# A decoder layer on one core: ranks summed ahead of plain transposes in the final sum, a row-place step two half slots later, and expert tiles that start without a wait

## The chip, the cores and the metric

The kernel is one program on one core of a Trainium2 chip. The metric is the device time of one execution in microseconds; the time before is the median of three runs. Engines are named as in the profile: PE (TensorE), DVE (VectorE, "Vector" below), ACT (ScalarE, "Scalar"), POOL (GpSimd), SP (SyncE, which issues most DMAs).

## What is computed

A pre-norm decoder layer on x of 16 x 128 tokens of 256 features, all in float32:

```
x = x + attention(layernorm(x))          # 32 heads, latent queries (192) and keys (64), rotary part of 64, causal softmax
x = x + wkv(layernorm(x), ctx)           # recurrence over 128 steps with running maxima
h = layernorm(x)
probs = softmax(h @ Wr);  weights, selected = top_k(probs, 2)      # 8 experts, F = 176
moe    = sum over the 2 chosen experts of weight * (silu(h @ Wg) * (h @ Wu)) @ Wd
shared = sigmoid(h @ Wsg) * (silu(h @ Sg) * (h @ Su)) @ Sd         # F = 704
x = x + moe + shared
```

## The kernel before

x lies feature-major in SBUF: 128 partitions by `KT` = 2 tiles by 2048 tokens. Attention goes over four chunks of 512 tokens. The recurrence and the router go over eight waves of 256 tokens (`NW`). A wave is cut into numbered parts (0 to 20), and a table for each engine says in which slot it does which part. Six waves run beside the attention. The last two (w = 6 and 7, `LATE_WAVES` on) run beside the shared FFN.

The shared FFN is 24 tiles t (four chunks of six column tiles); each has an even half slot h = 2t and an odd one, 48 half slots in all. On PE an even half does `gate_and_up(t)` (12 matmuls: hh,wfh, hl,wfh and hh,wfl) and an odd one `down(t - 2)` (six: acth,wfh and the like). Scalar does the Silu of a tile in its even half and, one tile later, rounds the product to `acth`; Vector multiplies gate and up in the odd half (the act_s rows, called the mix below); POOL takes the rest `actl` in the next even half. Between them each engine does the wave parts that `PE_HALF`, `DVE_HALF`, `ACT_HALF` and `POOL_HALF` give for h - 12 (w - 6), so wave 7 follows wave 6 by twelve halves, and pieces of the expert weights are split into a high and a low part (the eg and ed rows).

The parts that matter here: part 15 on Vector is `choose` (softmax, ranks, top 2, counts); part 17 transposes the rows and Scalar copies them to `hrow`; part 18 is four small matmuls on PE (picked and counts rows) that count tokens per expert, and on Vector `row_places`, six small operations (L1028 to L1039) that turn the counts into places and end with `meta_set`; for w = 7 `expert_tables` follows in the same part (L1058 to L1074, the table tabi, `table_set`). Parts 19 and 20 on POOL scatter the rows to `hs` in DRAM by four indirect DMAs. `GATES_AT` says after which half slot PE spreads the sigmoid gates of a chunk over the tokens (`spread_gates`, the ident,sig rows) and Scalar copies them; all of this shares one PSUM bank, so gates 2 wait for `meta_set` of wave 6 and gates 3 for `table_set`. `take_shared(c)` on Vector multiplies the shared sum of a chunk by its gates and adds it to x (L1143, L1145), which frees PE's banks for `down` of the next chunk (`z_added`).

Then come `NT` = 39 expert tiles of 128 rows, a four-deep pipeline: SP reads a tile of rows by the table, PE transposes it (L1802), Scalar rounds it to `hTh` (L1390), Vector takes the rest `hTl` (L1178 to L1181), PE multiplies by the expert's gate and up weights, Scalar and Vector make `acts`, PE transposes them, multiplies by the down weights, Scalar weighs the rows and POOL scatters them to `ys`, one rank after the other. Before the first tile PE waits for all of `z_added`.

The final sum: SP reads `ys` back into `ysr`, for each chunk of 512 tokens and each of the two ranks 512 KB (L587); PE turns them feature-major and adds the ranks by multiplying each 128x128 block by the identity and accumulating the two in PSUM; Vector adds the two banks of a chunk to x (L1197); SP stores the chunk (L591). PE's lines are told apart by operands, since L1414 is a helper that issues every matmul.

## Time and profile before

| | |
|---|---|
| median of 3 runs | 1068.12 us (1066.74 to 1068.66) |
| the profiled execution | 1062.47 us |
| its span, first to last instruction | 1060.7 us |
| mean granted PE clock | 0.942 of full speed |
| PE / DVE / POOL / ACT busy | 89% / 65% / 53% / 47% |
| PE's share of the chain that ended last | 49% |
| DMA | 130.97 MB, mean 123 GB/s |

A busy share is taken over the whole span and says little of one stage. The stages touched here lie in the last fifth: the waves beside the shared FFN (about 820 to 928 us), the expert tiles (to about 1030) and the final sum (to the end). For them one reads the instructions in order of time, each with the idle time of its engine just before it and what ended it.

### The profile page before, as it was taken

The numbers are of one execution on the slowest core, as the hardware profiler recorded it, in microseconds if no ns is written. First come the engines' busy times: TensorE is split into PE (matmuls) and PEld (weight loads), VectorE is DVE, ScalarE is ACT, GpSimd is POOL, SyncE is SP. The second block draws the span as 40 slices with busy tenths as digits, with TensorE's granted clock in tenths as the row PEclk, the third lists the DMA queues.
The fourth block names the chain that finished last, engine by engine and source line by source line (L and its number), as shares of the span: only waits on it lengthen the run. The fifth ranks groups of instructions, "written<-read, shape, count | busy, mean of one in ns | idle before, by whom it ended". The sixth has DMA issues, their size and how long they took to land.

```text
span 1060.7 us, 17532 instructions
## 1 busy us (share of the span) xinstructions
PE 941.0 (89%) x5345; PEld 716.8 (68%) x5345; DVE 688.8 (65%) x1428; ACT 497.7 (47%) x1691; POOL 562.0 (53%) x533
## 2 busy tenths in 40 slices
PE   5999699999998988998997899898868979979976
PEld 3668567767776766766765676675646757778876
DVE  1155656666679778769779677888736687345541
ACT  1312255555554554554554555554646544335540
POOL 1102544545556686667577577666538674314440
PEclk8987799999998999998999999999999989979998
DMA  9994156565543443352333353351203221123327
GB/s 286 267 265 147 43 153 217 182 184 176 145 123 85 115 144 86 105 159 80 95 113 98 105 169 95 107 152 46 65 23 90 65 61 54 36 71 101 117 75 238
DMA packets 79354, 130.97 MB, mean 123 GB/s; under 512 B 10624, under 2 KB 47936, under 8 KB 79264
## 3 DMA queue, kind: packets, MB, share of 16 engines
q1 hardware_dynamic: 62800, 82.76, 28.0%
q0 software_dynamic: 16464, 47.10, 14.1%
q8 instruction: 46, 0.75, 0.3%
q14 instruction: 44, 0.36, 0.1%
HBM read 71.98 MB, written 41.06 MB: 107 GB/s over the span
## 4 chain that ended last, share of the span: by engine, by line
PE 49%; DVE 15%; POOL 15%; issue 11%; ACT 4%; DMA 4%; SPq 0%; DVEq 0%; POOLq 0%; ACTq 0%
PE ps L1414 45%; POOL qa L642 5%; DMA qs<-qt 3%; PE ps L1532 2%; POOL p L647 2%; DVE qt L855 2%; DVE nmax L861 2%; ACT p L1263 2%; DVE qa L852 1%; DVE ps L1095 1%; POOL e2b L668 1%; DVE oTl L873 1%; PE ps L1802 1%; PE ps L1824 1%; DVE bb L964 1%
## 5 line engine op out<-in xcount | busy, mean ns | idle before, releaser
L647 POOL TENSOR_TENSOR p<-p,pinv 128x512 f32<-128x512 f32 x128 | 133.0, 1039 | 201.6 <-DVE pinv L868 201.3
L1263 ACT ACTIVATE p<-ps,nmax 128x128 f32<-128x128 f32 x512 | 180.8, 367 | 114.8 <-DVE nmax L861 112.7
L642 POOL TENSOR_TENSOR qa<-qa,qs 128x512 f32<-128x512 f32 x128 | 163.4, 1277 | 49.0 <-DMA qs<-qt 48.4
L1414 PEld LDWEIGHTS ps<-ka,qa 128*128 128x128 f32 x1024 | 139.7, 198 | 3.6
L1414 PE MATMUL ps<-ka,qa 128*128 128x128 f32 x1024 | 138.3, 279 | 0.0
L1277 ACT ACTIVATE oTh<-ps 128x256 fp32r<-128x256 f32 x128 | 49.1, 384 | 187.3 <-PE ps L1414 187.3
L1414 PE MATMUL ps<-qn1h,mw 128*128 128x512 f32 x256 | 116.5, 455 | 10.0 <-DVE mw L775 7.0
L852 DVE TENSOR_TENSOR qa<-ps,rope 128x512 f32<-128x512 f32 x128 | 87.2, 681 | 53.4 <-PE ps L1414 52.9
L1414 PE MATMUL ps<-pT,ckv 128*64 128x256 f32 x512 | 85.0, 411 | 32.1 <-ACT pT L1270 31.9
L1263 ACT ACTIVATION_READ_ACCUMULATOR p<-ps,nmax 128x1 f32 x512 | 105.0, 205 | 0.0
L1414 PE MATMUL ps<-oTh,wo 128*128 128x512 f32 x256 | 98.9, 427 | 1.7 <-DVE oTl L873 0.9
L861 DVE TENSOR_REDUCE nmax<-ps 128x4 f32<-128x512 f32 x128 | 88.5, 691 | 5.7 <-PE ps L1414 1.9
L855 DVE TENSOR_TENSOR qt<-ps,rope 64x512 f32<-64x512 f32 x128 | 88.9, 694 | 4.5 <-DMA qs<-qt 0.5
L1532 PEld LDWEIGHTS ps<-ident,p 128*128 128x128 f32 x512 | 60.2, 143 | 34.6 <-issue 23.8
L1414 PE MATMUL ps<-qn,mw 128*128 128x512 f32 x256 | 83.3, 408 | 0.0
L1532 PE MATMUL ps<-ident,p 128*128 128x128 f32 x512 | 82.7, 286 | 0.0
L1270 ACT ACTIVATE pT<-ps 128x512 f32<-128x512 f32 x128 | 77.7, 607 | 5.2 <-PE ps L1532 4.7
L761 POOL DMA_INDIRECT ys<-yrow,row_at x39 | 38.0, 973 | 67.9 <-ACT yrow L1406 67.1
L873 DVE TENSOR_TENSOR oTl<-ps,oTh 128x256 fp32r<-128x256 f32 x128 | 54.4, 425 | 30.1 <-ACT oTh L1277 26.6
L1414 PEld LDWEIGHTS ps<-oTh,wo 128*128 128x128 f32 x256 | 48.8, 191 | 35.3 <-issue 23.8
L1414 PEld LDWEIGHTS ps<-qn1h,mw 128*128 128x128 f32 x256 | 51.1, 200 | 21.2 <-DVE mw L775 8.4
L1414 PEld LDWEIGHTS ps<-pT,ckv 128*64 128x64 f32 x512 | 25.6, 136 | 50.6 <-ACT pT L1270 38.3
(231 smaller groups left out, 2010.6 us busy)
## 6 DMA issues: line engine op xcount, KB each, us to landing
mw<-mws POOLq DMA_DIRECT2D x24, 1024.0 KB, 5.5
hs<-hrow SPq DMA_DIRECT2D x64, 258.0 KB, 8.5
qs<-qt SPq DMA_DIRECT2D x256, 64.0 KB
wo<-wos POOLq DMA_DIRECT2D x24, 512.0 KB, 4.1
mws<-mw SPq DMA_DIRECT2D x8, 1024.0 KB, 8.1
raw_m<-in_head SPq DMA_DIRECT2D x8, 896.0 KB, 6.2
raw_v<-in_head SPq DMA_DIRECT2D x8, 640.0 KB, 5.8
rows<-hs SPq DMA_DIRECT2D x39, 129.0 KB, 2.1
```

The lines of the kernel that those rows point to most:

```text
L642: pool.tensor_tensor(query, query, qs[:, job % 2, :], ALU.subtract).then_inc(q_set, 1)
L647: pool.tensor_tensor(p[:, n % 3, :, :], p[:, n % 3, :, :], pinv[:, n % 3, :].unsqueeze(2).to_broadcast([128, HG, S]), ALU.mult).then_inc(s ...
L761: pool.indirect_dma_start(ys_d, bass.IndirectOffsetOnAxis(row_at[:, i % META:i % META + 1], 0), yrow[:, i % YR, :], None, bounds_check=TOP ...
L852: dve.tensor_tensor(by_b(qa[:, par, job % HG, :]), by_b(query_bank(job)), over_b(rope[:, 0, :]), ALU.mult).then_inc(qcos_set, 1)
L855: dve.tensor_tensor(by_b(qt[KVLR:, job % 2, :]), by_b(query_bank(job)[KVLR:, :]), over_b(rope[KVLR:, 1, :]), ALU.mult).then_inc(qt_set, 1)
L861: dve.tensor_reduce(nmax[:, n % 2, :], bank(S_BANK + n % 2).rearrange("p (h k) -> p h k", h=HG), AX.X, ALU.max, negate=True).then_inc(max_ ...
L873: dve.tensor_tensor(oTl[:, par, :, b * S:b * S + S], bank(PV_BANK)[:, 0:NP * S].rearrange("p (a s) -> p a s", a=NP), f32(oTh[:, par, :, b ...
L1263: last = act.activation(p[:, n % 3, hd, :], bank(S_BANK + n % 2)[:, hd * S:hd * S + S], ACT.Exp, bias=nmax[:, n % 2, hd:hd + 1], accum_out ...
L1270: act.activation(pT[:, n % 2, :, :].rearrange("p h q -> p (h q)"), bank(PT_BANK), ACT.Copy).then_inc(pT_set, 1)
L1277: act.activation(oTh[:, par, :, b * S:b * S + S], bank(PV_BANK)[:, 0:NP * S].rearrange("p (a s) -> p a s", a=NP), ACT.Copy).then_inc(oTh_s ...
L1414: return pe.matmul(out, lhsT, rhs, start=start, stop=stop, **kw)
L1532: last = pe.transpose(bank(PT_BANK)[:, j * S:(j + 1) * S], p[:, n % 3, j, :], ident[:, :])
```

## The change

Three edits. In the final sum Vector and POOL first add the two ranks in SBUF (POOL batch 0 of a chunk, Vector batches 1 to 3), PE transposes the sum by plain transposes and signals after each bank instead of after both. Part 18 moves from half 21 to 23 on PE and Vector and the scatters from 22 to 24 on POOL (for wave 7 twelve later: 33 to 35 and 34 to 36); the spreading of gates 2 moves from half 24 to 25. PE's wait for `z_added` moves from before the expert tiles to behind them. Two start-up semaphores are merged into a third to make room for the two new ones.

```diff
-PE_HALF = {0: (0,), 1: (1,), 2: (2,), 15: (11,), 16: (12,), 17: (13,), 18: (14,), 20: (17,), 21: (18,)}
+PE_HALF = {0: (0,), 1: (1,), 2: (2,), 15: (11,), 16: (12,), 17: (13,), 18: (14,), 20: (17,), 23: (18,)}
 DVE_HALF = {0: (0,), 1: (1,), 2: (2,), 4: (3, 4), 6: (6,), 7: (7,), 8: (8,), 9: (9,), 10: (10,), 15: (11,), 16: (12,),
-            17: (13,), 18: (14,), 19: (15,), 21: (18,)}
+            17: (13,), 18: (14,), 19: (15,), 23: (18,)}
-POOL_HALF = {1: (1,), 3: (3,), 6: (6,), 8: (8, 9), 16: (12,), 18: (14,), 22: (19, 20)}
-GATES_AT = {4: 0, 5: 1, 24: 2, 38: 3}
+POOL_HALF = {1: (1,), 3: (3,), 6: (6,), 8: (8, 9), 16: (12,), 18: (14,), 24: (19, 20)}
+GATES_AT = {4: 0, 5: 1, 25: 2, 38: 3}
...
+            for c in range(NCH):
+                pool.wait_ge(ys_in[c], 16 * TOPK)
+                pool.tensor_tensor(ysr[:, c, 0, 0:1, :], ysr[:, c, 0, 0:1, :], ysr[:, c, 1, 0:1, :], ALU.add
+                                   ).then_inc(summed, 1)
...
+            def sum_ranks(c):
+                dve.wait_ge(ys_in[c], 16 * TOPK)
+                dve.tensor_tensor(ysr[:, c, 0, 1:, :], ysr[:, c, 0, 1:, :], ysr[:, c, 1, 1:, :], ALU.add
+                                  ).then_inc(summed_more, 1)
+
             for c in range(NCH):
+                sum_ranks(c)
                 for m in range(KT):
-                    dve.wait_ge(comb_done, c + 1)
+                    dve.wait_ge(comb_done, KT * c + m + 1)
                     dve.tensor_tensor(x[:, m, toks(c)], x[:, m, toks(c)], bank(4 + 2 * (c % 2) + m), ALU.add
                                       ).then_inc(comb_added, 1)
...
             pe.wait_ge(hrow_set, NW)
-            pe.wait_ge(z_added, KT * NCH)
             for i in range(NT + 3):
...
+            pe.wait_ge(z_added, KT * NCH)
             for c in range(NCH):
-                pe.wait_ge(ys_in[c], 16 * TOPK)
+                pe.wait_ge(summed, c + 1)
+                pe.wait_ge(summed_more, c + 1)
                 now(pe, comb_added, KT * (c - 1))
                 for m in range(KT):
                     for b in range(BC):
-                        for k in range(TOPK):
-                            last = mm(bank(4 + 2 * (c % 2) + m)[:, b * S:(b + 1) * S],
-                                      ysr[:, c, k, b, 128 * m:128 * (m + 1)], ident[:, :], k == 0, k == TOPK - 1)
-                last.then_inc(comb_done, 1)
+                        last = pe.transpose(bank(4 + 2 * (c % 2) + m)[:, b * S:(b + 1) * S],
+                                            ysr[:, c, 0, b, 128 * m:128 * (m + 1)], ident[:, :])
+                    last.then_inc(comb_done, 1)
```

What the tables move shows in the order of the instructions. Vector's queue around half slots 21 to 23, wave 6, before (`act_s` are the mixes of tiles 10 and 11, `place` to `hrow<-wts` the row places):

```order
L1162 TENSOR_TENSOR act_s<-act_s,ps 128x512
L1028 TENSOR_TENSOR place<-ps,cf 128x16
L1030 TENSOR_TENSOR chosen<-chosen,place 128x32
L1032 TENSOR_REDUCE placed<-chosen 128x4
L1036 CAST pos<-placed 128x4
L1037 COPY hrow<-cf 128x4
L1039 COPY hrow<-wts 128x4
L1095 RECIPROCAL ps<-ps 128x256
L1152 TENSOR_TENSOR ed<-stage,ed 128x512
L980 TENSOR_TENSOR ps<-g,ps 128x512
L983 TENSOR_TENSOR x<-x,ps 128x256 x2
L1162 TENSOR_TENSOR act_s<-act_s,ps 64x512
```

and in the changed kernel:

```order
L1166 TENSOR_TENSOR act_s<-act_s,ps 128x512
L1099 RECIPROCAL ps<-ps 128x256
L1156 TENSOR_TENSOR ed<-stage,ed 128x512
L984 TENSOR_TENSOR ps<-g,ps 128x512
L987 TENSOR_TENSOR x<-x,ps 128x256 x2
L1166 TENSOR_TENSOR act_s<-act_s,ps 64x512
L1032 TENSOR_TENSOR place<-ps,cf 128x16
L1034 TENSOR_TENSOR chosen<-chosen,place 128x32
L1036 TENSOR_REDUCE placed<-chosen 128x4
L1040 CAST pos<-placed 128x4
L1041 COPY hrow<-cf 128x4
L1043 COPY hrow<-wts 128x4
```

The six operations of the row places went behind wave 7's reciprocal, an ed piece, the last two steps of its recurrence and the mix of tile 11.

PE's queue at the end of half slot 21 and the start of 22 before, the counts between down 8 and tile 11:

```order
L1414 MATMUL ps<-acth,wfl 128x512
L1414 MATMUL ps<-picked,earlier 128x8
L1414 MATMUL ps<-counts,ones 128x8
L1414 MATMUL ps<-picked,earlier 128x8
L1414 MATMUL ps<-counts,ones 128x8
L1414 MATMUL ps<-hh,wfh 64x512
L1414 MATMUL ps<-hl,wfh 64x512
L1414 MATMUL ps<-hh,wfl 64x512
```

and at the end of half slot 23, now between down 9 and tile 12 (in halves 21 and 22 nothing stands between down 8 and tile 11):

```order
L1424 MATMUL ps<-acth,wfl 128x512
L1424 MATMUL ps<-picked,earlier 128x8
L1424 MATMUL ps<-counts,ones 128x8
L1424 MATMUL ps<-picked,earlier 128x8
L1424 MATMUL ps<-counts,ones 128x8
L1424 MATMUL ps<-hh,wfh 128x512
L1424 MATMUL ps<-hl,wfh 128x512
L1424 MATMUL ps<-hh,wfl 128x512
```

The four count matmuls went 18 matmuls later; the gates of chunk 2 (ident,sig, x4) went behind the six matmuls of down 10.

The end of Vector's queue before, from the last acts of the expert tiles on:

```order
L1187 TENSOR_TENSOR acts<-gated,ps 128x176
L1192 TENSOR_TENSOR al<-ps,ah 128x256
L1187 TENSOR_TENSOR acts<-gated,ps 128x176
L1192 TENSOR_TENSOR al<-ps,ah 128x256 x2
L1197 TENSOR_TENSOR x<-x,ps 128x512 x8
```

and now:

```order
L1191 TENSOR_TENSOR acts<-gated,ps 128x176
L1196 TENSOR_TENSOR al<-ps,ah 128x256 x2
L1200 TENSOR_TENSOR ysr<-ysr 128x768
L1207 TENSOR_TENSOR x<-x,ps 128x512 x2
L1200 TENSOR_TENSOR ysr<-ysr 128x768
L1207 TENSOR_TENSOR x<-x,ps 128x512 x2
L1200 TENSOR_TENSOR ysr<-ysr 128x768
L1207 TENSOR_TENSOR x<-x,ps 128x512 x2
L1200 TENSOR_TENSOR ysr<-ysr 128x768
L1207 TENSOR_TENSOR x<-x,ps 128x512 x2
```

Between the adds of two chunks stands the sum of the ranks of the next one.

## Rows read from the trace of the kernel before

**Rows 1.** The page: the chain that ended last, by engine.

```profile
PE 49%; DVE 15%; POOL 15%; issue 11%; ACT 4%; DMA 4%; SPq 0%; DVEq 0%; POOLq 0%; ACTq 0%
```

**Rows 2.** Timeline from 1028: start us, us, engine, line, operation, out<-in, count [idle before <-releaser].

```profile
1038.80 17.07 PE L1414 MATMUL ps<-ident,ysr 128*128 128x128 f32 x128 [9.36 <-DMA ysr<-ys]
...
1048.76 1.28 DVE L1197 TENSOR_TENSOR x<-x,ps 128x512 f32<-128x512 f32 x2 [2.29 <-PE ps L1414]
...
1055.90 1.28 DVE L1197 TENSOR_TENSOR x<-x,ps 128x512 f32<-128x512 f32 x2 [2.29 <-PE ps L1414]
```

**Rows 3.** Windows, final sum: stretch, us, busy PE PEld DVE ACT POOL, clock, DMA, GB/s.

```profile
1033.00:1034.00 1.00, 0.00 (x0) 0.00 (x0) 0.00 (x0) 0.00 (x0) 0.00 (x0) 0.93 0.00 0
...
1043.00:1044.00 1.00, 1.00 (x7) 1.00 (x6) 0.00 (x0) 0.00 (x0) 0.00 (x0) 0.50 1.09 345
1044.00:1045.00 1.00, 1.00 (x11) 1.00 (x10) 0.00 (x0) 0.00 (x0) 0.00 (x0) 0.95 1.10 348
...
1047.00:1048.00 1.00, 1.00 (x12) 1.00 (x10) 0.00 (x0) 0.00 (x0) 0.00 (x0) 1.00 0.24 84
```

**Rows 4.** Timeline, hand-over from the shared FFN to the expert tiles.

```profile
929.05 1.29 DVE L1145 TENSOR_TENSOR x<-x,ps 128x512 f32<-128x512 f32 x2
...
930.59 0.66 PE L1802 MATMUL ps<-ident,rows 128*128 128x128 f32 x2 [3.10 <-DVE x L1145]
...
931.84 0.41 DVE L1181 TENSOR_TENSOR hTl<-ps,hTh 128x256 fp32r<-128x256 f32 x1
```

**Rows 5.** Windows, the last waves and the hand-over (two slices of one us).

```profile
850.00:870.00 20.00, 12.74 (x54) 9.07 (x55) 18.64 (x33) 7.60 (x12) 13.67 (x12) 0.83 0.15 40
...
928.00:929.00 1.00, 0.00 (x0) 0.00 (x0) 0.96 (x2) 0.00 (x0) 0.00 (x0) 0.52 0.00 0
...
941.00:942.00 1.00, 1.00 (x8) 1.00 (x7) 0.44 (x2) 0.70 (x2) 0.00 (x0) 0.65 0.41 122
```

**Rows 6.** Timeline of PE, wave 6 beside tiles 11 to 13.

```profile
858.92 0.19 PE L1414 MATMUL ps<-picked,earlier 128*128 128x8 bf16 x1 [6.66 <-DVE counts L1021]
...
867.89 1.05 PE L1414 MATMUL ps<-ident,sig 128*128 128x128 f32 x8
...
870.15 0.40 PE L1414 MATMUL ps<-hh,wfh 128*128 128x512 f32 x1
```

**Rows 7.** Timeline of Vector in the same stretch.

```profile
861.72 0.66 DVE L1162 TENSOR_TENSOR act_s<-act_s,ps 128x512 f32<-128x512 f32 x1
...
864.43 1.26 DVE L1039 COPY hrow<-wts 128x4 f32<-128x4 f32 x1
...
865.60 1.75 DVE L1095 RECIPROCAL ps<-ps 128x256 f32<-128x256 f32 x1
...
867.39 0.69 DVE L1152 TENSOR_TENSOR ed<-stage,ed 128x512 fp32r<-128x512 f32 x1
```

**Rows 8.** Timeline of GpSimd (POOL) in the same stretch.

```profile
854.39 1.72 POOL L699 TENSOR_TENSOR eg<-stage,eg 128x704 fp32r<-128x704 f32 x1
856.07 1.30 POOL L743 TENSOR_TENSOR actl<-act_s,acth 128x512 fp32r<-128x512 f32 x1
...
864.37 1.29 POOL L743 TENSOR_TENSOR actl<-act_s,acth 128x512 fp32r<-128x512 f32 x1
```

**Rows 9.** Timeline, wave 7's places and tables, gates 3, down 18.

```profile
894.04 0.17 DVE L1028 TENSOR_TENSOR place<-ps,cf 128x16 f32<-128x16 f32 x1
...
900.67 0.24 DVE L1074 CAST tabi<-sqw 128x78 int32<-128x78 f32 x1
...
904.19 1.05 PE L1414 MATMUL ps<-ident,sig 128*128 128x128 f32 x8
...
909.73 0.19 PEld L1414 LDWEIGHTS ps<-acth,wfh 128*128 128x128 f32 x1 [0.39 <-issue]
```

**Rows 10.** Timeline, two sizes that price the new operations.

```profile
849.28 0.60 PE L1670 MATMUL ps<-ident,xw 128*128 128x128 f32 x4
...
896.53 0.48 DVE L1063 TENSOR_TENSOR sqw<-cf,tots 128x312 f32<-128x312 f32 x1
```

More of the change, by code:

```diff
@@ L323, in decoder_program @@
         scattered = sem("scattered")
-        const_set, iota_set, fill_set = sem("const_set"), sem("iota_set"), sem("fill_set")
+        const_set, summed, summed_more = sem("const_set"), sem("summed"), sem("summed_more")
         cast_set = sem("cast_set")
@@ L528, in _ @@
             load_v(0)
-            sp.wait_ge(fill_set, 1)
+            sp.wait_ge(const_set, 2)
             for j in range(FILLS):
@@ L609, in _ @@
             pool.memset(hrow[:, 0, 0, D:D + 1], NOWHERE)
-            pool.memset(hrow[:, 0, 0, D + 1:], 0.0).then_inc(fill_set, 1)
+            pool.memset(hrow[:, 0, 0, D + 1:], 0.0).then_inc(const_set, 1)
             pool.iota(ci[:, 0:32].rearrange("p (t k) -> p t k", k=TOPK), [[128, B], [TOK, TOPK]], base=0,
@@ L615, in _ @@
                 last = pool.iota(ci[:, lo:lo + n], [[step, n]], base=base, channel_multiplier=across)
-            last.then_inc(iota_set, 1)
+            last.then_inc(const_set, 1)
             def raise_power(cols, ready, done, t):
@@ L757, in _ @@
             pool.wait_ge(wkv_done, NW)
-            pool.iota(spare_i[:, :], [[128, NT]], base=TOPK * TOK, channel_multiplier=1).then_inc(iota_set, 1)
+            pool.iota(spare_i[:, :], [[128, NT]], base=TOPK * TOK, channel_multiplier=1).then_inc(const_set, 1)
             for i in range(NT):
@@ L884, in recurrence_constants @@
             def recurrence_constants():
-                dve.wait_ge(iota_set, 1)
+                dve.wait_ge(const_set, 3)
                 link(dve.tensor_copy(cf[:, :], ci[:, :]))
@@ L1169, in _ @@
             dve.memset(acts[:, :, FE:], 0.0)
-            dve.wait_ge(iota_set, 2)
+            dve.wait_ge(const_set, 4)
             wave.link(dve.tensor_copy(spare[:, :], spare_i[:, :]))
```

## The prediction, made before the changed kernel ran

> **What bounds the kernel now.** I read the chain that ended last first, then in time order the three stretches that the diff touches: the shared FFN with the last two waves beside it, the hand-over to the expert tiles, the final sum. The chain lies 49% on PE [rows 1], so what counts in each stretch is where PE stands still, or does work that need not be there.
>
> *The final sum.* PE waits for the reads of ysr. Its ysr rows start at 1038.80, when the first chunk is in, and last 17.07 us; Vector's two adds of each chunk follow PE, the last pair from 1055.90 to 1057.18, and the last store ends the span at 1060.7 [rows 2]. The reads are over in the slice that starts at 1047 [rows 3], ten microseconds before the last add, so PE sets this stretch and not the DMA. The 64 matmuls by the identity left 128 records: two passes each. PE runs at 1.2 GHz until about 1044.05 and at 2.4 GHz after (granted 0.50 before, 0.95 in that slice) [rows 3]. A chunk is 32 records: 3.57 us at full clock (two chunks lie between the adds at 1048.76 and 1055.90), 6.3 at first. So a record takes 0.11 us at 2.4 GHz and 0.22 at 1.2.
>
> *The hand-over.* PE's last down matmul ends at 927.49; then it waits 3.10 us for the x of Vector's `take_shared`, before it transposes the first rows at 930.59. Behind them come Scalar's hTh and Vector's hTl, ended at 932.25 [rows 4]. The clock falls to 1.2 GHz at about 928.0 and is back at about 941.35 [rows 5].
>
> *The last waves.* PE stands still for 6.66 us, until 858.92, on Vector's `choose` of wave 6. The gates follow at 867.89, and tile 13 (the matmuls hh,wfh) at 870.15 [rows 6].
>
> **The change, part by part.** All sums are against the profiled execution.
>
> *1. Final sum.* Of 128 records 32 stay, one pass each: four transposes into each of two banks per chunk. That a transpose leaves one record and takes 0.11 us at full clock is seen in x4 in 0.60 us (three steps of 0.11 and a tail of 0.27) [rows 10]; at half clock two take 0.66 [rows 4], so four take about 1.09 and eight 1.98. Each chunk now needs its sum first. For Vector's 128x768 the nearest rows are 128x512 at 0.69 and 128x312 at 0.48 [rows 7, 10]: 1.0 ns an element, so 0.94 us. GpSimd's 128x256 comes from 128x704 at 1.72 and 128x512 at 1.29 [rows 8]: 2.2 to 2.5 ns an element, so 0.63.
> The two share a port: Vector's copy of four elements took 1.26 us and ended at 865.69, beside GpSimd's actl that ended at 865.66 [rows 7, 8]. In chunk 0 both sums start together, so I take them one behind the other, 1.57. Later chunks have landed, and been summed by GpSimd, while Vector still adds the chunk before from PSUM.
> At 1.2 GHz a chunk is then: sum 0.94, 0.13 to PE, all eight transposes over 2.11 after the sum (the first bank's add lies inside), the second add 0.05 later for 0.65, a further 0.03: 3.78 us. Behind the new waits stand only these adds on Vector and nothing on GpSimd; SP waits for the second add as before. From 1038.80: chunk 0 ends at 1038.80 + 1.57 + 2.81 = 1043.18, chunk 3 at + 3 x 3.78 = 1054.5. Before it was 1057.18: **-2.7**. At 2.4 GHz from chunk 1 on it would be 0.94 + 1.45 + 0.68 = 3.07 a chunk, end 1052.4: -4.8. I take 1.2 GHz: the clock rose here only after 5.2 us of PE without a pause, and in [rows 5] only some eleven microseconds after work began with pauses in it; now PE works 1.9 of each 3.8. The stores of the first chunks go out while reads run. They are 512 KB, 1.5 us each at 345 GB/s; even if two of them push the last chunk back, from 1047.5 to 1050.5, Vector comes to it only at 1050.7. Cost nothing; without that cover up to 1.
>
> The Trainium skill ("TensorE: Matmul & The Clock Gate", section "Loop structure matters more than you think") shows a loop in which Vector empties PSUM between groups of matmuls and holds that this does not break warmth; by it the later chunks could return to full clock and part 1 would be -4.8. The rows above decide for the slow value. Its page "GPSIMD Engine Reference" (section "Engine selection") gives two-input adds to VectorE, GpSimd being about 2x slower. That speaks against GpSimd's quarter, and the trace agrees on the ratio (2.5 against 1.0 ns an element).
>
> *2. Expert tiles skip the wait.* PE's first two transposes need only rows, landed long since, and move to about 927.6; hTh follows them. But hTl(0) stands behind `take_shared(3)` on Vector, which ends at 930.34 [rows 4]. So the stall is not removed but shortened: two small copies (0.14 together) and hTl (0.41) end at about 930.9 instead of 932.25: **-1.4**. If the clock returns at the same moment as before (941.35) and not 1.4 us earlier, PE does 1.4 us more of its work slow and half is lost: -0.7. That is the near bound; the far one is -3, the whole wait. The moved wait itself is long met when PE reaches it.
>
> *3. Row places two half slots later.* PE: the four small count matmuls of wave 6 go behind tile 11 and down 9, so the 6.66 us idle goes. What is late next? Matmuls of 512 columns go 0.23 us apart (the gates and six of them fill 867.89 to 870.15 [rows 6]). PE does the twelve of tile 11 (852.3 to 855.1), then waits for the actl that GpSimd ends at 857.4 behind the eg piece [rows 8]; down 9 and tile 12's gate go to 860.5; its up half waits for Vector's mix of tile 10, which ends at 862.4 [rows 7] as before, because Vector's order ahead of it is untouched. Down 10 then waits for GpSimd's next actl, ended at 865.66 [rows 8], and is over by 867.2. Then the gates, which wait for the row places, now behind more of Vector's queue: reciprocal 1.75 [rows 7], ed 0.6 (1.9 with the port taken), ps<-g,ps and the adds to x 1.4 (twice 128x512 at 0.69), mix 0.6, places 1.0 (six small operations at 0.17 [rows 9]; with the port taken 3.3, as from 862.4 to 865.69). All free gives 867.8, ed and half the places held 870.3; I take 869. Gates 0.8, then tile 13 at 869.9 instead of 870.15: **-0.25**, bounds -1.4 and +1.1. So Vector, not PE, sets this stretch, and one idle of 6.7 us becomes four of about 2.
> The scatters of wave 6 (four) and wave 7 (four) leave GpSimd's queue behind one actl more. That actl comes earlier; the scatters come later and are needed only for the expert rows at 927. SP's reads of these rows begin some 3.5 us later, still twenty before PE wants them. Cost nothing.
> Wave 7: from the first place at 894.04 to tabi, ended at 900.91, is 6.87 us [rows 9]. It now starts behind down 15 at about 897.35, so tabi is ready at 904.2 or, with the port taken, 905.2. PE's last gates, at 904.19 before, wait for it: +0.3, bounds 0 and 1.2. Vector's mixes of tiles 18 and 19 and `take_shared(2)` lie behind the tables, and down 18, which already waited 0.39 for x at 909.73 [rows 9], waits a bit more: +0.25, bounds 0 and 0.6. Both at the nearer end, since their rows show PE with hardly a gap there.
> Part 3 together: **+0.3**.
>
> Sum: -2.7 - 1.4 + 0.3 = **-3.8 us**. The profiled execution took 1062.47 us (span 1060.7 and 1.8 around it) and would be 1058.7. The three timed runs have a median of 1068.12, 5.6 above it; I take the difference over to them: **1064.3**. About 0.2% (2.1 us) is what a measurement can tell from no change.
>
> **Rivals.**
> - *The clock comes back in the final sum.* For it: PE comes back every 3.8 us, and its longest pause, some 1.8 us, is shorter than the 4.5 us from 1029.4 to 1033.9 (granted 0.93 in that slice) after which the clock fell [rows 3]. Against: the rise in [rows 5]. The page's rule leads here too. With part 1 at -4.8 and part 3 at its better bound: -4.8 - 1.4 - 1.4 = -7.6, 1060.5. Chance 0.20.
> - *The gain is handed back at the waits that take the place of the old ones.* Gates on late row places +1.1, gates on late tables +1.2, take_shared +0.6, the clock not earlier after the hand-over -0.7, with part 1 at -2.7: -0.5, 1067.6. For it: Vector is busy 18.64 of the 20 us from 850 [rows 5], so what is put behind it comes late. Against: each of the four must take its bad end. Chance 0.18. Here belongs too that a part does nothing, such as tile 0 finding its wait on Vector unchanged.
> - *Slower: the clock falls in the broken stretch.* Before, one idle of 6.66 us was followed by unbroken work, and the mean clock of 0.83 over these 20 us [rows 5] means 6.8 us at half clock. Now the four short idles may lower the clock with no dense work to raise it before 870; if it returns as late after tile 13 begins as it did after 930.59 (10.8 us), PE loses half of that, 5.4, and with the gates at +1.1 part 3 is +6.5: 6.5 - 4.1 = +2.4, 1070.5. It decides the sign from about 10 us of slow clock past 870 on. Against: no idle is as long as the one that the fall needed here. Chance 0.07.
>
> **How the numbers follow.** Forecast 0.55, rivals 0.20, 0.18 and 0.07. The forecast's own bounds run from -5.3 (part 3 best) to -2.0; nearly all of it and the first rival are faster by over 0.2%, the second rival is mostly within: faster 0.73, same 0.20, slower 0.07. The range goes from the first rival's 1060.5 to the second's 1067.6; what is left out is the third and the outer halves of the other two, under 2 in 10.
>
> **What would show it.** Right: 32 ysr records on PE at 0.22 us a step, granted clock 0.50 to the end; adds of a chunk every 3.8 us; hTl(0) right behind take_shared's x; no PE idle over 3 us between 850 and 870, yet tile 13 within a microsecond of 870. Wrong: granted clock 1.00 in the last 12 us (first rival); a long PE wait on hrow or tabi (second); clock 0.50 beyond 872 (third); or Vector's sum well over 0.94 in every chunk, a port conflict that I gave to chunk 0 alone.

## The result, and the profile after

The changed kernel took 1059.51 us (median of 8 runs, 1055.48 to 1068.23), the kernel before, run beside it on the same chip, 1066.12 (8 runs). The ratio of the two is 0.9946, with a 95% interval of 0.9924 to 0.9968: 5.8 us faster, where 3.8 was forecast. The kernel before came out 2.0 us below the 1068.12 of its first three runs. Level and gain together put the median 1.0 us below the range, which ended at 1060.5.

The page of the changed kernel, its chain that ended last by engine (answers to [rows 1]):

```profile
span 1059.4 us, 17349 instructions
...
PE 42%; POOL 20%; issue 15%; DVE 14%; ACT 4%; DMA 4%; SPq 0%; POOLq 0%; DVEq 0%; ACTq 0%
```

This profiled execution took 1061.23 us, and its span is only 1.3 us shorter than the 1060.7 of before. The two spans must not be set against each other: the copy of wave 6's logits, ahead of all that the diff touches, starts at 845.19 in the trace of before and at 849.67 here, and anywhere from 843.4 to 850.4 in the other traces of this study. I therefore compare four stages behind that copy, each from its own marks: the **waves** (the copy to the end of PE's last down matmul), **hand-over and experts** (to the end of the last expert matmul), **to ysr** (to the first instruction on ysr), the **final sum** (to the end of the last add). Microseconds:

| kernel | waves | hand-over, experts | to ysr | final sum | all four |
|---|---|---|---|---|---|
| before | 82.29 | 101.97 | 9.35 | 18.38 | 211.99 |
| changed | 83.59 | 98.03 | 9.39 | 15.26 | 206.27 |
| difference | +1.30 | -3.94 | +0.04 | -3.12 | -5.72 |

The 5.7 us of the stages agree with the 5.8 of the timed runs, whose interval goes from 3.4 to 8.1 us.

**The final sum.** The timeline of the changed kernel, first chunk, second and last add (answers to [rows 2]):

```profile
1040.68 0.96 DVE L1200 TENSOR_TENSOR ysr<-ysr 128x768 f32<-128x768 f32 x1 [10.50 <-DMA ysr<-ys]
1040.73 1.49 POOL L766 TENSOR_TENSOR ysr<-ysr 128x256 f32<-128x256 f32 x1 [7.11 <-DMA ysr<-ys]
...
1042.32 1.94 PE L1855 MATMUL ps<-ident,ysr 128*128 128x128 f32 x8 [11.03 <-POOL ysr L766]
1043.44 0.69 DVE L1207 TENSOR_TENSOR x<-x,ps 128x512 f32<-128x512 f32 x1 [1.81 <-PE ps L1855]
1043.74 0.72 POOL L766 TENSOR_TENSOR ysr<-ysr 128x256 f32<-128x256 f32 x1 [1.52 <-DMA ysr<-ys]
1044.30 0.69 DVE L1207 TENSOR_TENSOR x<-x,ps 128x512 f32<-128x512 f32 x1 [0.17 <-PE ps L1855]
1044.90 0.95 DVE L1200 TENSOR_TENSOR ysr<-ysr 128x768 f32<-128x768 f32 x1
...
1046.00 1.94 PE L1855 MATMUL ps<-ident,ysr 128*128 128x128 f32 x8 [1.74 <-DVE ysr L1200]
...
1049.64 1.94 PE L1855 MATMUL ps<-ident,ysr 128*128 128x128 f32 x8 [1.70 <-issue]
1049.70 0.73 POOL L766 TENSOR_TENSOR ysr<-ysr 128x256 f32<-128x256 f32 x1 [2.23 <-DMA ysr<-ys]
...
1053.27 1.94 PE L1855 MATMUL ps<-ident,ysr 128*128 128x128 f32 x8 [1.70 <-issue]
...
1055.25 0.69 DVE L1207 TENSOR_TENSOR x<-x,ps 128x512 f32<-128x512 f32 x1 [0.16 <-PE ps L1855]
```

The loop that sets the pace is read along the start times: Vector's sum, 0.15 us to PE, eight transposes of which the second bank's are the last, the second add, the next sum. PE's transposes start 3.68, 3.64 and 3.63 us apart. In chunk 0 PE waits 1.64 us, not for Vector's 0.96 but for GpSimd's 1.49, which is twice the 0.72 that the same sum takes when Vector is not adding from SBUF.

Windows of the changed kernel, the last columns being granted clock, DMA share and GB/s (answers to [rows 3, 5]):

```profile
868.00:869.00 1.00, 1.00 (x3) 0.34 (x2) 0.96 (x2) 0.59 (x2) 1.00 (x2) 0.50 0.00 0
875.00:876.00 1.00, 1.00 (x6) 0.82 (x6) 0.25 (x1) 0.87 (x2) 0.70 (x1) 1.00 0.71 154
936.00:937.00 1.00, 0.28 (x2) 0.31 (x3) 0.58 (x4) 0.00 (x0) 0.00 (x0) 0.59 0.00 0
939.00:940.00 1.00, 0.57 (x3) 0.17 (x1) 0.34 (x1) 0.70 (x2) 0.00 (x0) 0.71 0.31 68
1050.00:1051.00 1.00, 1.00 (x7) 1.00 (x6) 0.24 (x1) 0.00 (x0) 0.42 (x1) 0.50 1.07 414
```

PE worked at 1.2 GHz to the end of the final sum, as forecast. A slice that a change of clock falls into tells when it came: 0.59 at 936 means 0.18 us at full and 0.82 at half clock, a fall at 936.18; 0.71 at 939 a return at 939.58. So after the hand-over PE was slow for 3.40 us. Read in the same way, the two slices in [rows 5] give 928.04 and 941.70 for before, 13.66 us (the prediction put the return at 941.35).

**The hand-over.** Its timeline in the changed kernel (answers to [rows 4]); the last down matmul ends at 933.26:

```profile
933.20 0.44 PE L1811 MATMUL ps<-ident,rows 128*128 128x128 f32 x2
...
934.83 1.28 DVE L1149 TENSOR_TENSOR x<-x,ps 128x512 f32<-128x512 f32 x2
...
936.17 0.41 DVE L1185 TENSOR_TENSOR hTl<-ps,hTh 128x256 fp32r<-128x256 f32 x1
...
936.73 0.66 PE L1811 MATMUL ps<-ident,rows 128*128 128x128 f32 x2 [3.09 <-DVE hTl L1185]
```

The idle time is as long as before (3.09 against 3.10), but one pair of transposes is now ahead of it. Before, a second idle of 1.15 us stood behind that pair, and this one is gone (trace of before):

```profile
932.40 0.66 PE L1802 MATMUL ps<-ident,rows 128*128 128x128 f32 x2 [1.15 <-DVE hTl L1181]
```

hTl ends 3.32 us after the last down matmul instead of 4.76: 1.44 earlier.

**The last waves.** PE's timeline in the changed kernel, with the last of Vector's row places (answers to [rows 6, 7]; take 4.48 off a time to set it beside one of before):

```profile
861.97 0.50 PE L1424 MATMUL ps<-acth,wfh 128*128 128x512 f32 x1 [2.45 <-POOL actl L743]
...
863.47 0.18 PE L1424 MATMUL ps<-picked,earlier 128*128 128x8 bf16 x1
...
866.98 0.50 PE L1424 MATMUL ps<-hh,wfh 128*128 128x512 f32 x1 [1.80 <-DVE act_s L1166]
...
870.67 0.79 PE L1424 MATMUL ps<-acth,wfh 128*128 128x512 f32 x1 [1.51 <-POOL actl L743]
...
872.19 0.16 DVE L1043 COPY hrow<-wts 128x4 f32<-128x4 f32 x1
...
872.97 0.63 PE L1424 MATMUL ps<-acth,wfl 128*128 128x512 f32 x1
873.40 1.69 PE L1424 MATMUL ps<-ident,sig 128*128 128x128 f32 x8
...
874.85 0.48 PE L1424 MATMUL ps<-hh,wfh 128*128 128x512 f32 x1
```

The one idle of 6.66 us has become three, of 2.45, 1.80 and 1.51 us, released by the actl, the mix and the actl that were named. The fourth, PE's wait for the row places ahead of the gates, did not come: these were done at 872.35, and PE reached the gates only at 873.40, straight out of down 10. Tile 13 begins 25.18 us after the logits instead of 24.96.

The clock fell to 0.50 at 867.9 (granted 0.95 in the slice from 867) and was back at 874.7 (0.63 in the slice from 874), for 6.8 us. In that stretch the matmuls of down 10 follow each other by 0.43 us instead of 0.23, and the gates hold PE for 1.45 us instead of 0.80. So the third rival's mechanism was there, but the clock did not stay low; and in the trace of before it was 0.50 just as long behind the single idle, from 856.4 to 863.2.

Wave 7 in the changed kernel (answers to [rows 9]):

```profile
902.08 0.17 DVE L1032 TENSOR_TENSOR place<-ps,cf 128x16 f32<-128x16 f32 x1 [0.83 <-PE ps L1424]
...
902.74 1.31 DVE L1040 CAST pos<-placed 128x4 int32<-128x4 f32 x1
...
909.37 0.24 DVE L1078 CAST tabi<-sqw 128x78 int32<-128x78 f32 x1
```

PE reaches the last gates at 909.04 and stands for 0.72 us until tabi is written. The conversion of four elements took 1.31 us, beside an actl of GpSimd that took 1.29 from 902.73; in the trace of before the same conversion took 0.17.

### The profile page after: what moved, and what is told of

Read it like the earlier page. It is cut to its first block, busy times and chain, and to the rows that moved or that the text cites. A ratio compares the mean times of both kernels' runs of the same rounds, so it can differ in the third digit from the quotient of the medians.

```text
span 1059.4 us, 17349 instructions
## 1 busy us (share of the span) xinstructions
PE 932.8 (88%) x5249; PEld 705.9 (67%) x5249; DVE 692.2 (65%) x1432; ACT 497.5 (47%) x1691; POOL 565.7 (53%) x537
## 4 chain that ended last, share of the span: by engine, by line
PE 42%; POOL 20%; issue 15%; DVE 14%; ACT 4%; DMA 4%; SPq 0%; POOLq 0%; DVEq 0%; ACTq 0%
PE ps L1424 38%; POOL qa L642 7%; POOL p L647 4%; DMA qs<-qt 3%; PE ps L1542 2%; DVE qt L859 2%; DVE nmax L865 2%; ACT p L1273 1%; DVE ps L1099 1%; POOL hs L692 1%; POOL wo L714 1%; POOL actl L743 1%; DVE qa L856 1%; POOL e2b L668 1%; PE ps L1833 1%
## 5 line engine op out<-in xcount | busy, mean ns | idle before, releaser
L1424 PE MATMUL ps<-maskb,identb 128*128 128x512 bf16 x128 | 51.2, 400 | 12.9 <-POOL qa L642 12.9
```

The lines of the kernel that those rows point to most:

```text
L1424: return pe.matmul(out, lhsT, rhs, start=start, stop=stop, **kw)
```

## The experiments

Each of the 15 runs was also timed in five rounds beside the kernel before. The stages, read with the same marks:

| run | waves | hand-over, experts | to ysr | final sum | all four | ratio of times [95%] |
|---|---|---|---|---|---|---|
| e4_before_again | 82.18 | 101.55 | 9.35 | 18.56 | 211.64 | 0.9997 [0.9976, 1.0018] |
| e1_sum_only | 82.42 | 101.64 | 9.36 | 15.24 | 208.66 | 0.9978 [0.9962, 0.9993] |
| e2_skip_only | 82.81 | 99.43 | 9.72 | 18.14 | 210.10 | 0.9975 [0.9955, 0.9995] |
| e3_places_only | 83.66 | 101.01 | 9.62 | 18.22 | 212.51 | 0.9996 [0.9973, 1.0018] |
| e5_sum_skip | 82.30 | 99.44 | 9.37 | 15.26 | 206.37 | 0.9937 [0.9909, 0.9965] |
| e11_after_again | 83.61 | 98.06 | 9.49 | 15.25 | 206.41 | 0.9954 [0.9934, 0.9974] |
| e14_wave6_later | 82.47 | 99.24 | 9.46 | 15.25 | 206.42 | 0.9949 [0.9930, 0.9968] |
| e15_wave7_later | 83.34 | 97.99 | 9.34 | 15.26 | 205.93 | 0.9938 [0.9916, 0.9960] |
| e9_fill_before | 82.84 | 97.98 | 9.54 | 17.35 | 207.71 | 0.9951 [0.9934, 0.9969] |
| e10_fill_skip | 82.35 | 96.82 | 9.46 | 17.59 | 206.22 | 0.9950 [0.9932, 0.9969] |
| e13_after_filled | 83.63 | 97.08 | 9.71 | 15.26 | 205.68 | 0.9949 [0.9936, 0.9962] |
| e6_warm_start | 82.39 | 99.41 | 9.29 | 14.67 | 205.76 | 0.9923 [0.9893, 0.9952] |
| e7_split_shared | 82.42 | 98.08 | 9.64 | 15.25 | 205.39 | 0.9914 [0.9884, 0.9943] |
| e8_vector_sums | 82.31 | 99.19 | 9.49 | 15.69 | 206.68 | 0.9942 [0.9912, 0.9972] |
| e12_all_filled | 82.37 | 95.48 | 9.43 | 12.59 | 199.87 | 0.9896 [0.9866, 0.9925] |

A ratio's interval is some 2 us to either side, so the timed runs decide only the larger questions; a stage that no edit touches repeats within about 0.5 us from trace to trace, often within 0.1. The old final sum is the exception: it depends on when the clock comes back in it. That was 5.3 us after its first record in the kernel before, 5.7 in e4 (18.56 us), but 3.6 in e10 (17.59) and 3.1 in e9 (17.35), where nothing in this stage was edited. Against e9's the gain of part 1 would be 2.1 us and not 3.1. The changed final sum has no such return of the clock and repeats within 0.02.

### Each part alone, and the kernel before once more

e1 takes parts 2 and 3 back:

```diff
-GATES_AT = {4: 0, 5: 1, 25: 2, 38: 3}
+GATES_AT = {4: 0, 5: 1, 24: 2, 38: 3}
...
+            pe.wait_ge(z_added, KT * NCH)
             for i in range(NT + 3):
...
-            pe.wait_ge(z_added, KT * NCH)
             for c in range(NCH):
```

(and the entries 23, 23 and 24 of the tables go back to 21, 21 and 22). 

> Only the final sum is changed. Theory (the three parts add up, each in its own stretch): from the landing of the first ysr chunk to the end of the last add of L1207's kind 15.3 us instead of the 18.4 of before, granted clock 0.50 there to the end; from the logits of wave 6 (Vector's second last lg row) to PE's last down matmul 82.3 us as before; about 3.1 us faster than before in the timed runs, ratio 0.997. Rival (the sum's gain comes with the other parts or is lost to the port between the two adders): less than 1.5 us.

e2 is the kernel before with the wait moved (every kernel here but before, e4 and e9 also keeps the merged start-up semaphores):

```diff
-            pe.wait_ge(z_added, KT * NCH)
             for i in range(NT + 3):
...
+            pe.wait_ge(z_added, KT * NCH)
             for c in range(NCH):
                 pe.wait_ge(ys_in[c], 16 * TOPK)
```

> Only PE's wait ahead of the expert tiles is moved. Theory A (the clock is a matter of where each execution stands when PE stops, and only 1.4 us belong to the edit): from the last down matmul to the first ysr chunk 110 us where the clock falls early and returns late as in the profile of before (111.3), 107.5 where it returns early as in the profile of the changed kernel; timed 1 to 2 us faster, ratio 0.9985. Theory B (two early transposes change what the clock does, every time): granted clock back at full within 4 us of the second pair of transposes, the stretch near 107.4, timed 3.9 us faster, ratio 0.9963.

e3 is the kernel before with the four tables of the change. 

> Only the row places, scatters and gates are moved. Theory (Vector's queue decides, and the last gates wait for the tables): no PE idle of 6.7 us but four of about 2; from the logits of wave 6 to the last down matmul 83.6 us against 82.3, so 1.3 us slower than before, ratio 1.001. Rival (the idle that went was worth something, and the changed kernel's extra came from elsewhere): 80 to 82 us there and 1 to 2 us faster.

e4 is the kernel before, unchanged. 

> The kernel before once more, unchanged, as a second execution with a profile. Ratio 1.000 within its interval. From the first to the last instruction the stretches up to 840 us may differ by some us; the last waves (82.3) and the final sum (18.4) should repeat within 0.3. The hand-over to the first ysr chunk (111.3) repeats if the clock behaves the same each time, and varies by 1 to 3 us if it depends on the execution.

Measured: e1's final sum is 15.24, the changed kernel's to 0.02, so part 1 owes nothing to the others. e2's second stage is 99.43, 2.5 less than before and more than the 1.4 of the edit itself. Neither of its two theories holds: the clock was back 11.5 us after the last down matmul, not within 4 us of the second pair, and e4 and e11 below show that it does not differ from one execution of a kernel to the next. e3's waves are 83.66, 1.4 longer, with three idles and not four, its second stage is 1.0 shorter, and its time not told from no change. With the wait in its old place its clock fell only 2.94 us after the last down matmul and was slow for 10.24 us instead of 13.66. e4 repeats before within 0.5 us in every stage: 101.55 after 101.97 for the second, with the slow stretch as long, so the slow clock after the hand-over belongs to the kernel, not to one execution.

### Is part 3 worth its place?

e5 is the changed kernel with the tables put back (the second half of e1's diff left as it was). 

> The changed kernel with the row places, scatters and gates put back to their old half slots. Theory (that part costs 1.3 us and the others stand alone): about 7 us faster than before, ratio 0.9933, and 1.3 us faster than the changed kernel; from the logits of wave 6 to the last down matmul 82.3 us. Rival (the later places are needed for the rest): no faster than the changed kernel's ratio of 0.9946.

e11 is the changed kernel once more, unchanged. 

> The changed kernel once more as a second execution with a profile. Theory (the 98.0 us from the last down matmul to the last expert matmul were one state of the clock, fallen late and back early): the stretch lies between 98 and 99.5, the last waves again at 83.6 and the final sum at 15.3. Rival (the later row places set the clock up this way each time): 98.0 again, with the clock back within 7 us of the last down matmul.

e5's waves are 82.30, the 1.3 us are back; but it is no faster than the changed kernel (0.9937 against 0.9946 and 0.9954). What it wins in the waves it loses after the hand-over, 99.44 against 98.03, and e11 repeats it with 98.06, so its rival holds: the early return belongs to the kernel. The granted clock by slices of one us says why: in e5 it falls 0.63 us after the last down matmul and is back 10.87 us after it; in the changed kernel it falls after 2.92 and is back after 6.32, in e11 after 2.90 and 6.32.

e14 and e15 move one wave alone, by this edit to e5 (6 in e14, with the gates of wave 6 at half slot 25; 7 in e15, with them at 24):

```diff
+PLACED_LATER = 7
...
-    return [(w, part) for w in range(LATE_WAVES, NW) for part in table.get(h - WAVE_HALVES * (w - LATE_WAVES), ())]
+    return [(w, part) for w in range(LATE_WAVES, NW) for at, parts in table.items() for part in parts
+            if at + WAVE_HALVES * (w - LATE_WAVES) + (2 if w == PLACED_LATER and part >= 18 else 0) == h]
```

> e5 with the row places, scatters and gates of wave 6 alone in the later half slots; wave 7's stay. Theory (wave 6's move costs 0.2 us, wave 7's 1.1, of them 0.8 at the gates behind the tables): last waves 82.5 us. Rival (wave 6's carries the loss): 83.4. For the clock: if the early return after the hand-over (98.05 us instead of 99.4 to the last expert matmul) comes from the 6.7 us idle that went at 850 us, it is seen here; if it comes from wave 7's delay, not.

> e5 with the row places, scatters and tables of wave 7 alone in the later half slots; wave 6's stay. Theory: last waves 83.4 us, PE idle 0.7 us at the last gates on tabi. Rival: 82.5. For the clock as in e14, the other way round.

Wave 6's move costs 0.17 us in the waves (82.47), wave 7's 1.04 (83.34). PE at the last gates, timeline of e15:

```profile
907.25 1.13 PE L1426 MATMUL ps<-ident,sig 128*128 128x128 f32 x8 [0.72 <-DVE tabi L1080]
```

The wait for tabi is that of the changed kernel to the hundredth. And the early return of the clock comes with wave 7 (6.46 us after the last down matmul, 97.99 in the stage), not with wave 6 (10.56 us, 99.24). That much these traces show, one each of e14 and e15 beside two of the changed kernel; by what way the delay brings the clock back early stays open.

### What the slow clock after the hand-over costs

To hold the clock, spare matmuls of 512 bf16 columns into a bank that nobody reads fill the pause. They add work and change no output. e9 adds 14 ahead of the wait of the kernel before, e10 adds 13 to e2 behind the first pair of transposes, e13 the same 13 to the changed kernel:

```diff
+            def fill_pe(n, to=4):
+                for _ in range(n):
+                    mm(bank(to), ones[:, :], ones[:, :].unsqueeze(1).to_broadcast([128, 4, 128]), True, True)
...
+                    if i == 0:
+                        fill_pe(13)
```

> The kernel before with 14 spare matmuls of 512 columns (bf16, into a free bank, 3.1 us) on PE while it waits for take_shared ahead of the expert tiles. Theory (the fall of the clock in this wait costs more than the wait itself): granted clock 1.00 throughout, the stretch from the last down matmul to the last expert matmul about 97 us instead of 101.7, so 4 to 5 us faster. Rival (the expert tiles start up slowly for another reason, and the clock costs little there): under 1.5 us, stretch above 100.

> e2 (PE's wait moved behind the expert tiles) with 13 such matmuls behind the first pair of transposes. Theory (the edit itself moves the work up by 1.4 us and the other 0.8 to 1.1 us seen in e2 and e5 come from the clock): clock 1.00 throughout, stretch 1.4 us shorter than in e9, so about 95.6. Rival (all 2.3 us belong to the edit): 94.7 or less; or (none does, all is clock): as e9.

> The changed kernel with 13 spare matmuls behind the first pair of transposes of the expert tiles, so that the clock can not fall there. Theory (the later row places cost 1.3 us and, in both profiles of the changed kernel, only brought the clock back early after the hand-over): last waves 83.6 us, last down to last expert matmul 96.8 as in e10. Rival (they shorten the hand-over itself): below 95.8.

Timeline of PE in e10, from the first transposes of rows to the second:

```profile
925.72 0.44 PE L1810 MATMUL ps<-ident,rows 128*128 128x128 f32 x2
926.00 2.97 PE L1419 MATMUL ps<-ones 128*128 128x512 bf16 x13
...
929.25 0.41 PE L1810 MATMUL ps<-ident,rows 128*128 128x128 f32 x2 [0.28 <-DVE hTl L1181]
```

and two windows of e10:

```profile
928.00:929.00 1.00, 0.96 (x5) 0.23 (x3) 1.00 (x5) 0.00 (x0) 0.00 (x0) 1.00 0.00 0
936.00:937.00 1.00, 1.00 (x8) 1.00 (x7) 0.35 (x4) 0.74 (x2) 0.00 (x0) 1.00 0.14 46
```

In all three the clock reads 1.00 throughout the stage. With the wait in its old place the clock is worth 101.97 - 97.98 = **4.0 us** (3.6 and 3.7 from the 101.55 of e4 and the 101.64 of e1), more than the 3.1 us of the wait that lets it fall; with the wait moved 99.43 - 96.82 = 2.6. The edit itself is worth 97.98 - 96.82 = **1.2 us**. In e13 the stage is 97.08, near e10's: wave 7's delay shortens nothing here but the slow stretch. And e9, the old kernel with 14 useless matmuls in its wait, ends the stage as early as the changed one (97.98 and 98.03).

### The final sum: who adds, and at what clock

e8 lets Vector sum all four batches, on top of e5:

```diff
-            for c in range(NCH):
-                pool.wait_ge(ys_in[c], 16 * TOPK)
-                pool.tensor_tensor(ysr[:, c, 0, 0:1, :], ysr[:, c, 0, 0:1, :], ysr[:, c, 1, 0:1, :], ALU.add
-                                   ).then_inc(summed, 1)
...
-                dve.tensor_tensor(ysr[:, c, 0, 1:, :], ysr[:, c, 0, 1:, :], ysr[:, c, 1, 1:, :], ALU.add
+                dve.tensor_tensor(ysr[:, c, 0, :, :], ysr[:, c, 0, :, :], ysr[:, c, 1, :, :], ALU.add
```

> e5 with all four batches of a chunk summed by Vector and none by GpSimd. Theory (a shared port holds the two adders apart in chunk 0 alone): Vector's sum 1.20 us, PE starts 1.3 us after the first landing instead of 1.6, a chunk takes 3.9 us instead of 3.65, so chunk 0 gains 0.3 and three others lose 0.25 each: 0.4 us later in all, not to be told from e5 in the timed runs. Rival (GpSimd holds Vector in every chunk): 0.5 us or more earlier.

The timeline of e8:

```profile
1035.74 1.23 DVE L1196 TENSOR_TENSOR ysr<-ysr 128x1024 f32<-128x1024 f32 x1 [10.58 <-DMA ysr<-ys]
...
1037.12 1.94 PE L1850 MATMUL ps<-ident,ysr 128*128 128x128 f32 x8 [10.87 <-DVE ysr L1196]
```

PE starts after 1.38 us instead of 1.64, so chunk 0 is better off without GpSimd; each later chunk takes 3.85 to 3.89 instead of 3.63 to 3.68. Together +0.43 us: GpSimd's quarter is worth keeping, and just so.

e6 puts `fill_pe(45)` ahead of e5's final sum, so that the clock is at 2.4 GHz when it begins. 

> e5 with 45 spare matmuls of 512 columns (bf16, into a bank that nobody reads) on PE behind the last expert tile, so that it is busy until the first sum is ready. Theory (the clock at 1.2 GHz sets the pace of the final sum): the clock stands at 1.00 when chunk 0 comes, its eight transposes take 1.1 us instead of 1.9; if the clock then holds through pauses of 2 us, a chunk takes 3.07 us instead of 3.65 and the last add ends 2.3 to 2.8 us earlier after the first landing; if it falls after the first chunk, under 1 us is won. Rival (Vector's queue sets the pace and transposes at either clock are hidden): no change against e5.

Timeline of e6:

```profile
1029.55 9.89 PE L1424 MATMUL ps<-ones 128*128 128x512 bf16 x45
...
1039.00 0.96 DVE L1200 TENSOR_TENSOR ysr<-ysr 128x768 f32<-128x768 f32 x1 [10.39 <-DMA ysr<-ys]
...
1040.60 1.09 PE L1860 MATMUL ps<-ident,ysr 128*128 128x128 f32 x8 [1.16 <-POOL ysr L766]
...
1043.73 1.94 PE L1860 MATMUL ps<-ident,ysr 128*128 128x128 f32 x8 [2.05 <-DVE ysr L1200]
```

Chunk 0's transposes take 1.09 us, the next 1.94: the clock fell at about 1043.6 (granted 0.78 in that slice), four microseconds after the spare work ended at 1039.44, though 1.09 us of transposes lay between. The work of this stage did not hold the clock up, even from full speed; a start at 1.00 wins 0.6 us. Whether the pauses are to blame, or that the work is now transposes where the old final sum had matmuls by the identity, no run here separates: the spare work of e12 below is matmuls too.

e7 takes `take_shared(3)` apart, from e5: its first step ahead of the tile loop, each later one behind an hTl:

```diff
-            take_shared(NCH - 1)
+            def shared_step(i):
+                if i < 2:
+                    wave.link(dve.tensor_tensor(bank(Z_BANK + i), bank(Z_BANK + i), sgs[:, (NCH - 1) % 2, :], ALU.mult))
+                elif i < 4:
+                    dve.tensor_tensor(x[:, i - 2, toks(NCH - 1)], x[:, i - 2, toks(NCH - 1)], bank(Z_BANK + i - 2),
+                                      ALU.add).then_inc(z_added, 1)
+            shared_step(0)
...
+                if i < 3:
+                    shared_step(i + 1)
```

> e5 with the last take_shared cut up on Vector: one multiply before the first expert tile, the other multiply and the two adds behind the hTl of tiles 0, 1 and 2. Theory (what is left of the hand-over stall is Vector's take_shared ahead of hTl(0)): PE idle between the first and second pair of transposes 1.2 us instead of 3.1, 1.9 us saved, of which some 0.5 is paid back by hTl(1) and hTl(2); about 1.4 us faster than e5, more where the clock does not fall any more. Rival (PE waits as long for something else, Scalar or the expert registers): under 0.3 us.

Timeline of e7:

```profile
927.30 0.44 PE L1821 MATMUL ps<-ident,rows 128*128 128x128 f32 x2
927.46 0.70 DVE L1181 TENSOR_TENSOR ps<-ps,sgs 128x512 f32<-128x512 f32 x1 [1.46 <-PE ps L1434]
...
928.40 0.41 DVE L1193 TENSOR_TENSOR hTl<-ps,hTh 128x256 fp32r<-128x256 f32 x1
...
928.96 0.66 PE L1821 MATMUL ps<-ident,rows 128*128 128x128 f32 x2 [1.22 <-DVE hTl L1193]
```

One multiplication instead of the whole of `take_shared` is ahead of hTl now, and the idle of 3.09 us is 1.22: 1.36 us in the stage. So what was left of the stall did lie in Vector's queue, as the prediction had it. The clock still fell, 0.68 us after the last down matmul, and came back after 10.92.

e12 is e7 with spare matmuls in all these pauses: `fill_pe(5)` behind the first pair of transposes, `fill_pe(49, 0)` ahead of the final sum, `fill_pe(6, 0)` after each of its first three chunks. 

> e7 (both edits that gain, the last take_shared cut up) with spare matmuls in every pause: 5 in the hand-over, 49 ahead of the final sum, 6 behind each of its first three chunks. Theory: clock 1.00 from 928 us to the end, last down to last expert matmul 95 to 96 us, final sum 12.7 us instead of 15.3; about 5 us faster than e7, ratio to the kernel before 0.987. Rival (Vector and GpSimd set the pace once PE is fast): under 2 us faster than e7.

Timeline of e12:

```profile
1037.30 0.96 DVE L1210 TENSOR_TENSOR ysr<-ysr 128x768 f32<-128x768 f32 x1 [10.55 <-DMA ysr<-ys]
...
1039.83 1.46 PE L1434 MATMUL ps<-ones 128*128 128x512 bf16 x6
1040.35 0.72 POOL L766 TENSOR_TENSOR ysr<-ysr 128x256 f32<-128x256 f32 x1 [1.51 <-DMA ysr<-ys]
1040.79 1.10 DVE L1210 TENSOR_TENSOR ysr<-ysr 128x768 f32<-128x768 f32 x1
...
1042.04 1.06 PE L1872 MATMUL ps<-ident,ysr 128*128 128x128 f32 x8 [0.75 <-DVE ysr L1210]
...
1047.94 1.06 PE L1872 MATMUL ps<-ident,ysr 128*128 128x128 f32 x8 [0.58 <-issue]
1048.61 1.28 DVE L1217 TENSOR_TENSOR x<-x,ps 128x512 f32<-128x512 f32 x2 [0.77 <-PE ps L1872]
```

All transposes run at 2.4 GHz, a chunk takes 2.93 to 3.14 us, and the final sum 12.59 instead of 15.25. With the second stage at 95.48 the four stages are 5.5 us shorter than e7's. This is the fastest kernel of the study: 1053.83 us, ratio 0.9896 (0.9866 to 0.9925), which is 11 us under the kernel before, or 9.0 between the two medians.

## Why the prediction was right and wrong

- **What bounds the final sum.** Right: PE and Vector in turn. The last chunk's data came at 1049.70, and Vector took them up at 1052.22, so the reads had 2.5 us to spare.
- **Part 1, -2.7.** Right in mechanism and in the level of the clock, measured -3.1. Chunk 0 with the sums one behind the other ended 4.31 us after its start (4.38 forecast); a chunk is 3.63 to 3.68 us where 3.78 was summed up. The first rival (full clock in the final sum) fell: the granted clock is 0.50 to the end. That the pauses keep it there is argued and not shown, and the 5.2 us of unbroken work ahead of the clock's rise were one trace's: in e9 it rose after 3.1.
- **Part 2, -1.4.** The edit was priced rightly: hTl is 1.44 us earlier, and e9 against e10 gives 1.2 for it at a held clock. The step that failed is the sentence on the clock. It let the clock come back 1.4 us earlier at best and never asked whether the slow stretch gets shorter. It did: from 13.66 us to 10.24 in e2 and to 3.40 in the changed kernel. The stage gave -3.9, outside the far bound of -3, which was the length of the wait: but a wait also costs what PE loses at half clock behind it, here 3.6 to 4.0 us. Why the stretch has the length it has stays open.
- **Part 3, +0.3.** Measured +1.3 in the waves. The steps up to down 10 came as told. The next one failed: the gates of wave 6 were to wait for the row places, and did not. That they came at 873.40 - 4.48 = 868.92, where 869 was forecast, is luck: the row places were done at 867.87, as the sum with nothing held up has it (867.8), but PE was still in down 10, at half clock, which the forecast had left out. At that clock the gates took 1.45 us instead of 0.8, so tile 13 came 0.2 later instead of 0.25 earlier. The tables went as told: forecast 904.2 or, with the port taken, 905.2, measured 909.61 - 4.48 = 905.13. PE's last gates come 0.9 later than tile 13's delay accounts for, within the 0 to 1.2 given, where 0.3 was taken. Down 18 adds 0.2, as forecast. What the step also lacked is that the delay goes on into the hand-over, where it brought back 1.4 us (99.44 in e5, 98.03 here): timed, part 3 is worth nothing that these runs can tell.
- **Second rival** (the gain handed back): of its four ends the tables came near theirs (0.9 of 1.2) and down 18 took 0.2 of 0.6; the row places held nothing up, and the clock went the other way. **Third rival**: the clock did fall in the broken stretch, for the 6.8 us for which it had fallen before. There it held back the gates and tile 13; no run fills these pauses to price it.
- **The range.** Its inner bounds, -5.3 to -2.0, do not come out of the terms: part 3 at its best gives -2.7 - 1.4 - 1.4 = -5.5, at its worst -1.2, and the far bound of part 2 is not in them at all. With -3 for part 2 the sum alone is -5.4.
- **The level.** The forecast was hung on a median of three, 1068.12. Eight runs beside the changed kernel gave 1066.12, and the other rounds of before 1062.86 to 1065.41. From 1066.12 the forecast of -3.8 would have been 1062.3; the remaining 2.8 to the 1059.5 measured are the size of the parts and the noise of two medians (-5.8 by the ratio, -6.6 between the medians). By stages the gain missed by 1.9: 2.5 too little for the hand-over and 0.4 for the final sum, less 1.0 in the waves.

## What to carry to other kernels

Price a wait on PE in two parts: the idle time, and the microseconds of half clock behind it, read from the windows; here the second was the larger (3.6 to 4.0 us behind a wait of 3.1), and it can be bought back with a dozen spare bf16 matmuls in the pause. When a wait is moved on one engine, read what stands in the queue of the engine that it waited for: the wait went, and 3.09 us of idle stayed, behind `take_shared`, until that was split. And set the result against stages with marks of their own, since the work ahead of the change moved by nearly 7 us between traces though its code is the same. And a time that comes out as forecast says nothing of the step behind it: read what released the instruction, as at the gates of wave 6.

## What was not expected of the hardware

- **The slow stretch after the hand-over has few lengths, and they repeat.** Read by slices of the granted clock it lasted 13.66 us in the kernel before, e1 (13.64) and e4; 10.24 in e2, e3, e5, e6, e7 and e8; 6.82 in e14; 3.40 to 3.42 in the changed kernel, e11 and e15, with nearly the same work on PE. A kernel run twice gave the same length twice. So a small shift of work well ahead can move it by several microseconds. What picks the length stays open.
- **The final sum ran at 1.2 GHz even from a start at 2.4.** In e6 the clock fell four microseconds after the spare matmuls ended and stayed down; in e12 the same loop with its pauses filled stayed at 1.00. The Trainium skill's page "TensorE: Matmul & The Clock Gate", section "Loop structure matters more than you think", has Vector emptying PSUM between groups of matmuls as harmless to the clock, in a loop whose next matmuls follow immediately. Here PE stood for 1.7 us between two groups, so it is not that loop, and the rival that leant on it did not come true. The same page's section "A second HAM failure mode: psum-queue depth-cycling" tells of clocks that swing when PE idles briefly between groups; the changed kernel's final sum shows the low level but no swing, 0.50 throughout with 1.9 us of work in each 3.6.
- **Two-input adds from SBUF hold each other up, and the later one paid.** GpSimd's 128x256, begun 0.05 us after Vector's 128x768 of 0.96, took 1.49 us, and 0.72 to 0.73 where Vector was idle or adding from PSUM. In e12 GpSimd began first: it kept its 0.72, and Vector's sum took 1.10. "GPSIMD Engine Reference" of the Trainium skill, section "Key points", says that the two engines contend when Vector's instruction has two SBUF inputs; the traces agree.
